# Four chained image blocks on Trainium2: three PSUM banks for the logits and two for the maxima of the second attention, and a new order of the side work

## The chip, the cores and the metric

One Trainium2 chip, 8 cores, the same program on each; every core has 2 of the 16 images and nothing is exchanged. The time is that of the slowest core in device microseconds (us), median of the runs shown. "PE" is TensorE, "DVE" VectorE, "ACT" ScalarE, "POOL" GpSimd, "SP" SyncE, which issues most DMAs.

## What is computed

For x of shape (16, 256, 32, 32) in fp32, four blocks one after the other:

```
# block 0: per channel attention over rows, 128 channels, 32 x 32 each
Q, K, V = conv1x1(x)                     # 256 -> 128 channels
y = softmax(Q_c K_c^T) V_c               # for each image and channel c
x = batchnorm(conv1x1(y)) + x
# block 1: 8 heads of 32 over 1024 positions
q, k, v = w_qkv @ groupnorm32(x)
x = x + w_proj @ (softmax(q k^T) v)
# block 2: linear attention over channels, group norm with 16 groups, GELU
xn = groupnorm16(x); k, v = kv_w @ xn; q = softmax_c(k) / 16; k = softmax_n(k)
x = xn + out_w @ gelu(groupnorm16((k v^T)^T q))
# block 3: upsample by 2 (12 taps), leaky ReLU, downsample by 2
```

## The kernel before, in words

Each core does its images 0 and 1. A work order written out by hand says in which order the side pieces go: `FIRST` (line 71) before the second attention, `AHEAD` (line 86) between the first products for the maxima, `PERIOD` (line 92) inside the attention of either image, and `TAIL` (line 124) behind it. `walk` (line 461) goes through these lists once for each engine, and each engine takes from a piece what belongs to it. A piece is named by step and image: `wr0a.1` is the output product of block 0 for image 1. So the queues of all engines have the same order, and a piece's place in a list is its place in each queue.

**The second attention** (block 1) bounds the work around it. Per image there are 4 units (2 groups of 4 heads, 2 halves of the queries) of 8 key tiles, so 32 steps. A step `n` has two pairs. In each pair PE forms two logit products (`logits`, line 1204, recorded at L1216: 128 keys by 512 queries, one head), ACT takes the exponentials (L1049) into `prob`, and POOL adds them up (L593). The logits need each query's maximum in advance, so PE also forms the products in the other direction (`max_product`, L1238), and DVE reduces each to 128 maxima (L796). These run ahead by 10 halves of a step (`FIRST_MAXIMA`), and by 10 more that are caught up in the first ten steps (`maxima_at`, line 450): in those steps six maxima products stand beside the four logits, in the steps 10 to 53 four, in the last ten none. After pair 0 of a step PE multiplies the weights of the step before with the values (`values`, L1263, bank 4), four heads beside each other. In unit 0 of image 0, where two tiles are taken at once, only two stand beside each other.

PE's order from one values product to the next is therefore: values of step n-1; the pieces of slot 2n; pair 1 of step n, as logits, maxima, logits, maxima (in the first ten steps each maxima twice); the pieces of slot 2n+1; pair 0 of step n+1; values of step n. An even slot stands behind the values, an odd slot between the two pairs. `PERIOD[b]` is keyed by these slots, 0 to 63 per image. DVE and ACT have the pieces in the same places between their reductions and exponentials.

**The banks.** PSUM has 8 banks of 128 x 512 fp32. Logit k goes to bank k % 2 and waits for the exponential of logit k-2. Maxima product k goes to one of the banks 2, 3, 5 and waits for the reduction of product k-3; the first 16 go round over six banks. Banks 6 and 7 are the side pieces', by the table `BANK` (line 146), with the waits of `BANK_FREED` (line 1281).

**Block 0's attention** is 32x32 products, four beside each other (`scores0`, L1363; `values0`, L1375), 64 in a row into one bank. Group norm of block 1 and block 2 has a piece that makes the factors and then applies them to the two channel tiles, tile 0 on DVE (L730), tile 1 on ACT (L1099). Keys and queries are stacked as a high and a low part by DMAs (`stack`, issued at L487 and L489) ahead of the products; the row of maxima goes to the stack by a DMA of its own (L518).

## Time and profile before

| | us |
|---|---|
| median of 3 runs | 511.48 (511.03 to 534.75) |
| the profiled execution, its own time | 508.49 |
| its span on the slowest core (core 7) | 506.7 |
| spans of the 8 cores | 503.4 to 506.7 |
| mean granted clock of TensorE, by core | 0.953 to 0.969 |

The profile is one execution on the slowest core. A span counts from the first to the last instruction. Times in the rows are us from the span's start; "L1216" is line 1216 of the kernel. PE's matrix products are pipelined, so a record of 0.50 us doesn't keep the next one from starting 0.23 us later; the starts are what is to be read.

### The profile page before, as it was taken

How to read it: one execution, taken by the hardware profiler on the slowest of the kernel's cores; microseconds unless marked ns; L12 is line 12 of the kernel's file. 1: busy time of each engine (PE TensorE's matmuls, PEld its weight loads, DVE VectorE, ACT ScalarE, POOL GpSimd, SP SyncE). 2: the span in 40 equal slices, each digit the busy share in tenths (PEclk: the TensorE clock that was granted, in tenths of full speed). 3: DMA queues.
4: the chain of work that ended last, by engine and by line, in shares of the span. 5: the costliest groups of instructions: out<-in, count | busy, mean ns of one | idle time of the engine just before them, and what ended most of it. 6: DMA issues, size and time to landing. Idle time of an engine off the chain costs nothing.

```text
span 506.7 us, 7796 instructions; the slowest of 8 cores (503.4 to 506.7 us)
## 1 busy us (share of the span) xinstructions
PE 462.9 (91%) x3093; PEld 235.3 (46%) x3093; DVE 327.7 (65%) x571; ACT 230.7 (46%) x407; POOL 244.6 (48%) x121
## 2 busy tenths in 40 slices
PE   0989896999999999999999999999999899996794
PEld 0464652744434545544445564444565345662330
DVE  0266844977787996677776967994202698664484
ACT  1311221154446565566554555656885414563141
POOL 6000030067839959949779569599698000000000
PEclk9977897899999999999999999999999999999798
DMA  8500046500500004600360000000000000011002
GB/s 212 179 4 1 3 100 153 124 2 0 124 3 1 2 0 107 144 2 1 89 161 1 1 1 1 3 0 3 0 1 1 1 0 1 0 43 41 0 1 83
DMA packets 10068, 20.20 MB, mean 40 GB/s; under 512 B 2288, under 2 KB 3312, under 8 KB 10032
## 3 DMA queue, kind: packets, MB, share of 16 engines
q1 hardware_dynamic: 9024, 17.65, 13.4%
q0 software_dynamic: 432, 1.18, 1.0%
q10 hardware_dynamic: 576, 0.87, 0.7%
q8 instruction: 24, 0.39, 0.3%
q14 instruction: 12, 0.10, 0.1%
HBM read 4.95 MB, written 2.10 MB: 14 GB/s over the span
## 4 chain that ended last, share of the span: by engine, by line
PE 68%; DVE 14%; issue 10%; DMA 3%; ACT 2%; SPq 2%; POOL 0%; ACTq 0%; POOLq 0%
PE ps L1187 22%; PE ps L1216 13%; PE ps L1263 13%; PE ps L1238 10%; DVE mxh L796 5%; DMA ident<-in_ident 2%; DVE st L674 1%; PE ps L1490 1%; PE ps L1447 1%; PE ps L1273 1%; PE ps L1276 1%; SPq L487 1%; PE ps L1479 1%; PE ps L1363 1%; PE ps L1375 1%
## 5 line engine op out<-in xcount | busy, mean ns | idle before, releaser
L593 POOL TENSOR_TENSOR acc<-acc,prob 128x1024 f32<-128x1024 f32 x81 | 189.8, 2376 | 9.1 <-ACT prob L1049 7.7
L1049 ACT ACTIVATE prob<-ps 128x512 f32<-128x512 f32 x256 | 140.2, 595 | 88.0 <-PE ps L1216 83.0
L796 DVE TENSOR_REDUCE mxh<-ps 128x1 f32<-128x512 f32 x256 | 159.8, 680 | 30.3 <-PE ps L1238 29.7
L1216 PE MATMUL ps<-qs,ks 97*128 97x512 f32 x256 | 117.1, 468 | 1.0 <-ACT prob L1049 0.5
L1238 PE MATMUL ps<-ks,qs 96*128 96x512 f32 x256 | 102.7, 414 | 3.2 <-DVE mxh L796 1.5
L1216 PEld LDWEIGHTS ps<-qs,ks 97*128 97x128 f32 x256 | 47.7, 188 | 69.4 <-ACT prob L1049 52.3
L1263 PE MATMUL ps<-prob,vo 128*32 128x512 f32 x512 | 74.9, 604 | 1.3 <-ACT prob L1049 1.3
L586 POOL TENSOR_TENSOR acc<-prob 128x1024 f32<-128x1024 f32 x16 | 37.7, 2371 | 75.3 <-ACT prob L1049 67.9
L602 POOL TENSOR_TENSOR rstd<-gve,minus_half 128x2 f32<-128x2 f32 x6 | 4.2, 697 | 124.0 <-DVE gve L704 124.0
L1238 PEld LDWEIGHTS ps<-ks,qs 96*128 96x128 f32 x256 | 48.6, 190 | 24.7 <-DVE mxh L796 15.4
L1187 PE MATMUL ps<-stream,wq 128*128 128x512 f32 x48 | 26.3, 705 | 11.4 <-DMA ident<-in_ident 11.4
L1187 PE MATMUL ps<-xn,wqk 128*128 128x512 f32 x64 | 34.8, 683 | 0.5 <-DVE k L748 0.3
L1119 ACT ACTIVATE u<-ps 128x1024 f32<-128x1024 f32 x16 | 15.6, 1023 | 34.8 <-PE ps L1490 31.3
L1187 PE MATMUL ps<-wkv,xn 128*128 128x256 f32 x128 | 29.8, 382 | 0.4 <-ACT xn L1099 0.4
L1078 ACT ACTIVATE hi<-ps,vec 128x512 fp32r<-128x512 f32 x16 | 11.0, 688 | 37.8 <-PE ps L1187 23.5
L1187 PEld LDWEIGHTS ps<-wkv,xn 128*128 128x128 f32 x128 | 23.9, 190 | 6.6 <-issue 2.9
L1263 PEld LDWEIGHTS ps<-prob,vo 128*32 128x32 f32 x512 | 11.8, 108 | 28.5 <-issue 24.8
L785 DVE SCALAR_TENSOR_TENSOR lo<-ps,vec,hi 128x512 fp32r<-128x512 f32 x16 | 11.9, 741 | 16.7 <-ACT hi L1078 16.7
L1187 PEld LDWEIGHTS ps<-stream,wq 128*128 128x128 f32 x48 | 10.4, 224 | 24.0 <-issue 12.4
L1187 PEld LDWEIGHTS ps<-xn,wqk 128*128 128x128 f32 x64 | 13.6, 220 | 14.4 <-issue 12.0
L1187 PE MATMUL ps<-qe,wo 128*128 128x512 f32 x32 | 15.7, 649 | 5.0 <-ACT qe L1168 5.0
L1490 PE MATMUL ps<-qe,up_m 64*128 64x512 f32 x64 | 16.1, 614 | 0.6 <-DVE qe L918 0.6
(150 smaller groups left out, 482.3 us busy)
## 6 DMA issues: line engine op xcount, KB each, us to landing
qs<-hi SPq DMA_DIRECT2D x28, 128.0 KB, 2.4
ks<-hi SPq DMA_DIRECT2D x28, 128.0 KB, 2.3
stream<-in_x SPq DMA_DIRECT2D x4, 512.0 KB, 10.1
out<-xn SPq DMA_DIRECT2D x4, 512.0 KB, 2.6
qs<-lo SPq DMA_DIRECT2D x14, 128.0 KB, 2.4
ks<-lo SPq DMA_DIRECT2D x14, 128.0 KB, 2.3
wqk<-in_wqk SPq DMA_DIRECT2D x1, 512.0 KB, 7.4
wkv<-in_wkv SPq DMA_DIRECT2D x1, 512.0 KB, 9.9
```

What stands on the lines that cost most here:

```text
L586: pool.tensor_tensor(acc[:, total, :], prob[:, before // 2 % PROBS, was, :], prob[:, now, heads, :], ALU.add).then_inc(add_ok.sem, 1)
L593: pool.tensor_tensor(acc[:, total, :], acc[:, total, :], prob[:, now, heads, :], ALU.add)\
L785: dve.scalar_tensor_tensor(out=lo1[:, part, at], in0=ps[:, bank, :], scalar=v("b_qk", k), in1=hi1[:, part, at].bitcast(F32), op0=ALU.add, ...
L796: dve.tensor_reduce(mxh[:, k, e:e + 1], ps[:, max_bank(b, at), :], AX_X, ALU.max, negate=True).then_inc(max_ok.sem, 1)
L1049: act.activation(prob[:, at % PROBS, h, :], ps[:, k % 2, :], ACT.Exp).then_inc(p_ok.sem, 1)
L1078: act.activation(hi1[:, part, hf * HALF:(hf + 1) * HALF], ps[:, bank, :], ACT.Identity, bias=v("b_qk", k)).then_inc(hi1_ok.sem, 1)
L1119: act.activation(u2[i][:, q // 2, q % 2, :, :].rearrange("p a n -> p (a n)"), both(bank), ACT.Prelu, alpha=SLOPE).then_inc(u2_ok.sem, 1)
L1187: ins = pe.matmul(dst, lhsT, rhs, start=(n == 0), stop=(n == len(pairs) - 1))
L1216: pe.matmul(ps[:, k % 2, :], ks[0:STACK + 1, (u // 2) * Q4 + head, s * P:(s + 1) * P], qs[0:STACK + 1, u, head, :], start=True, stop=True) ...
L1238: pe.matmul(ps[:, max_bank(b, k), :], qs[0:STACK, u, head, tile * P:(tile + 1) * P], ks[0:STACK, (u // 2) * Q4 + head, e * HALF:(e + 1) * ...
L1263: ins = pe.matmul(ps[DH * head:DH * head + DH, 4, :], vo[:, tile, (u // 2) * Q4 + head, :], prob[:, (b * STEPS + n) % PROBS, h, :], start= ...
L1490: ins = pe.matmul(ps[:, bank + a, :], up_m[at, :], u1[i][at, half, p * HALF:(p + 1) * HALF], start=True, stop=True)
```

## The change

Six things. (1) The logits go round over the banks 0, 1, 5, so logit k waits for the exponential of logit k-3. (2) The maxima go round over the banks 2 and 3, so product k waits for the reduction of product k-2; the first 16 keep their six banks. (3) The 32x32 products of block 0 come in pieces of 16 matrix products, each with a place of its own in the order. (4) Of the group norms of block 1, image 1, and of block 2, image 0, ACT applies both channel tiles. (5) The side pieces have new places in all four lists, and new banks. (6) `bias.0` (8 one-column products and one small sum) moves from `FIRST` into slot 59 of image 0, `k1b.0` from slot 9 into `AHEAD`, `y0t.1` from `FIRST` into `AHEAD`. Cut to the core (the tables of banks follow from it, `values0` is split as `scores0` is):

```diff
@@ -62,17 +62,20 @@
+QUARTERS = ("", "x", "y", "z")
...
-    "flipq.0", "flipk.0", "l0qa.0", "l0qb.0", "flipv.0", "soft0a.0", "soft0b.0", "soft2a.0", "l0ka.0", "l0kb.0",
-    "flipq.1", "l0va.0", "l0vb.0", "soft1.0", "soft2b.0", "l0qa.1", "y0a.0", "corr0.0", "corr1.0", "y0b.0", "l0qb.1",
-    "av0.0", "prepare.0", "av1.0", "l0ka.1", "l0kb.1", "y0t.0", "wr0a.0", "flipk.1", "wr0b.0", "wr1a.0", "stats1a.0",
...
+    "flipq.0", "l0qa.0", "flipk.0", "l0qb.0", "flipv.0", "l0ka.0", "l0kb.0", "l0va.0", "l0vb.0", "corr0.0",
+    "corr0x.0", "corr0y.0", "corr0z.0", "corr1.0", "soft0a.0", "soft0b.0", "soft2a.0", "corr1x.0", "corr1y.0",
+    "corr1z.0", "soft1.0", "l0qa.1", "soft2b.0", "l0qb.1", "av0.0", "prepare.0", "y0a.0", "av0x.0", "av0y.0",
+    "av0z.0", "l0ka.1", "flipq.1", "av1.0", "av1x.0", "y0b.0", "y0t.0", "av1y.0", "av1z.0", "l0kb.1", "flipk.1",
...
@@ -80,9 +83,13 @@
 AHEAD = {
-    1: ("q1b.0",), 4: ("k1a.0",), 7: ("joinf.0", "v0a.0", "v0b.0"), 8: ("rowmaxf.0",), 9: ("v1a.0",),
+    1: ("q1b.0",), 3: ("v0a.0",), 7: ("k1a.0", "joinf.0", "v0b.0", "rowmaxf.0", "y0t.1"), 8: ("k1b.0", "v1a.0"),
 }
@@ -91,25 +98,27 @@
 PERIOD = (
     {
-        3: ("wr0a.1", "wr0b.1"), 4: ("join0.0", "rowmax0.0"), 9: ("k1b.0",), 14: ("join1.0", "rowmax1.0"),
-        15: ("diva0.0", "sum0.0", "divb0.0"), 16: ("stats1a.1", "raw0.0"), 25: ("divc0.0",),
-        27: ("wr1a.1", "join2.0", "divd0.0"), 30: ("rowmax2.0", "wr1b.1"), 31: ("stats1b.1", "v1b.0"),
-        33: ("raw1.0", "norm1a.1"), 34: ("norm1b.1",), 35: ("diva1.0", "divb1.0", "divc1.0", "sum1.0", "q0a.1"),
-        37: ("q0b.1", "divd1.0"), 39: ("k0a.1", "k0b.1"), 41: ("v0a.1",), 43: ("v0b.1", "join3.0"),
-        44: ("rowmax3.0",), 47: ("raw2.0",), 48: ("sum2.0",), 49: ("diva2.0",), 50: ("divb2.0",), 57: ("q1a.1",),
-        59: ("join0.1",), 60: ("rowmax0.1", "divc2.0"), 61: ("q1b.1",), 62: ("divd2.0",), 63: ("k1a.1",),
+        4: ("join0.0",), 6: ("rowmax0.0",), 7: ("wr0a.1",), 9: ("wr0b.1",), 11: ("stats1a.1",), 13: ("wr1a.1",),
+        14: ("join1.0", "rowmax1.0"), 15: ("raw0.0", "sum0.0", "diva0.0"), 17: ("wr1b.1",), 18: ("divb0.0",),
+        24: ("stats1b.1",), 25: ("v1b.0", "divc0.0"), 27: ("join2.0",), 29: ("rowmax2.0", "divd0.0"),
+        31: ("norm1a.1",), 32: ("raw1.0",), 35: ("sum1.0", "norm1b.1", "diva1.0"),
+        36: ("divb1.0", "divc1.0", "divd1.0", "q0a.1", "q0b.1", "k0a.1"), 37: ("k0b.1",), 41: ("v0a.1",),
+        43: ("join3.0",), 45: ("rowmax3.0",), 49: ("raw2.0", "q1a.1"), 50: ("diva2.0", "sum2.0"), 51: ("divb2.0",),
+        56: ("divc2.0",), 57: ("divd2.0",), 59: ("join0.1", "bias.0"), 60: ("rowmax0.1",), 61: ("q1b.1",),
+        62: ("k1a.1", "v0b.1"), 63: ("proj0a.0",),
     },
     {
-        1: ("diva3.0", "k1b.1", "divb3.0", "raw3.0", "sum3.0"), 3: ("proj0a.0",), 5: ("divc3.0",), 8: ("proj1a.0",),
-        9: ("v1a.1", "divd3.0"), 11: ("proj0b.0", "stats2a.0", "proj1b.0", "join1.1", "stats2b.0"), 12: ("v1b.1",),
-        13: ("rowmax1.1",), 14: ("norm2a.0",), 16: ("raw0.1", "sum0.1", "norm2b.0"), 19: ("kk0.0",), 21: ("kk1.0",),
-        27: ("join2.1", "kk2.0"), 28: ("diva0.1", "divb0.1", "rowmax2.1", "rmax0.0"), 29: ("kk3.0",),
-        32: ("raw1.1", "rmax1.0"), 33: ("kmax0.0", "qe0.0", "sum1.1", "kmax1.0"), 35: ("divc0.1",), 39: ("divd0.1",),
-        40: ("diva1.1",), 44: ("kmaxT.0", "join3.1"), 45: ("ksub0.0", "kmaxS.0", "rowmax3.1"),
-        47: ("vv0.0", "kexp0.0"), 48: ("raw2.1", "vv1.0"), 49: ("qe1.0", "vv2.0"), 50: ("sum2.1",), 51: ("vv3.0",),
-        53: ("ksub1.0", "divb1.1", "divc1.1", "divd1.1"), 54: ("kexp1.0",), 55: ("ctx0a.0", "qn0.0"),
-        57: ("ctx1a.0",), 58: ("qn1.0",), 59: ("qT0a.0", "ctx0b.0", "qT0b.0"), 60: ("ctx1b.0", "qT1a.0"),
-        61: ("stats3a.0", "qT1b.0", "o20a.0", "diva2.1", "divb2.1", "o20b.0", "o21a.0"), 62: ("o21b.0",),
+        1: ("diva3.0", "sum3.0", "divb3.0", "raw3.0"), 2: ("divc3.0",), 3: ("divd3.0", "proj1a.0"), 5: ("proj0b.0",),
+        7: ("stats2a.0", "k1b.1"), 11: ("join1.1", "proj1b.0"), 12: ("rowmax1.1",), 13: ("v1a.1", "stats2b.0"),
+        15: ("norm2a.0",), 17: ("sum0.1", "raw0.1", "norm2b.0"), 19: ("v1b.1", "diva0.1"), 20: ("divb0.1",),
+        22: ("divc0.1",), 23: ("vv0.0",), 25: ("kk0.0",), 27: ("kk1.0", "join2.1"), 28: ("divd0.1",),
+        29: ("rowmax2.1",), 32: ("kk2.0",), 33: ("sum1.1", "raw1.1"), 39: ("kk3.0",), 43: ("join3.1",),
+        44: ("diva1.1", "divb1.1"), 45: ("rmax0.0",), 46: ("rowmax3.1", "qe0.0"), 47: ("vv1.0", "kmax0.0"),
+        49: ("raw2.1", "divc1.1", "kmax1.0", "qe1.0", "kmaxT.0", "vv2.0", "kmaxS.0"),
+        50: ("kexp0.0", "sum2.1", "rmax1.0", "ksub0.0"), 51: ("vv3.0",), 52: ("kexp1.0",), 53: ("ctx0a.0",),
+        56: ("ksub1.0",), 57: ("qn0.0", "qn1.0", "ctx0b.0", "divd1.1", "ctx1a.0", "qT0a.0"), 58: ("ctx1b.0",),
+        59: ("stats3a.0", "stats3b.0", "qT0b.0", "qT1a.0"), 60: ("qT1b.0",),
+        61: ("o20a.0", "o20b.0", "diva2.1", "divb2.1", "divc2.1", "o21a.0", "o21b.0", "divd2.1"),
     },
 )
@@ -118,17 +127,19 @@
-    "stats3b.0", "divc2.1", "norm3a.0", "divd2.1", "norm3b.0", "diva3.1", "sum3.1", "proj0a.1", "divb3.1", "proj1a.1",
...
-    "kmaxT.1", "vv3.1", "ksub0.1", "ksub1.1", "kmaxS.1", "wd0.0", "hd10.0", "kexp0.1", "kexp1.1", "hd11.0", "ctx0a.1",
-    "qn0.1", "ctx0b.1", "ctx1a.1", "qn1.1", "ctx1b.1", "qT0a.1", "stats3a.1", "qT0b.1", "qT1a.1", "wd1.0",
...
+    "norm3a.0", "sum3.1", "norm3b.0", "proj0a.1", "diva3.1", "gelu.0", "divb3.1", "proj1a.1", "divc3.1", "divd3.1",
...
+    "o21a.1", "o21b.1", "norm3a.1", "norm3b.1", "wd1.0", "z0a.1", "z0b.1", "zt0.1", "z1a.1", "z1b.1", "wu00.1",
+    "gelu.1", "wu01.1", "zt1.1", "hu00.1", "hu01.1", "hu02.1", "wu10.1", "hu03.1", "wu11.1", "hd00.1", "hd01.1",
...
@@ -411,11 +426,15 @@
                  (avg16, consts["avg16"]), (up_w, filters["up_w"]), (up_m, filters["up_m"]), (dn_m, filters["dn_m"])]
         PREP_V = 8
         PREP_P = 5
-        MAX_BANKS = (2, 3, 5)
+        MAX_BANKS = (2, 3)
+        LOGIT_BANKS = (0, 1, 5)
         UNIT0_BANKS = (2, 3, 5, 0, 1, 4)
         def max_bank(b, k):
-            return UNIT0_BANKS[k % 6] if b == 0 and k < 2 * NT else MAX_BANKS[k % 3]
+            return UNIT0_BANKS[k % 6] if b == 0 and k < 2 * NT else MAX_BANKS[k % 2]
+        def logit_bank(b, k):
+            return LOGIT_BANKS[(b * STEPS * Q4 + k) % 3]
         def by_pairs(b, u):
@@ -967,10 +986,8 @@
                     variances(0, i)
                 elif name == "norm1b":
                     factors(0, i, "gn1_scale", "gn1_bias")
-                    if i:
-                        dve.wait_ge(v1_mm.sem, v1_mm(i - 1, 4))
-                    apply_norm(0, xn1, stream[i], xn1_ok)
+                    if i == 0:
+                        apply_norm(0, xn1, stream[i], xn1_ok)
                 elif name in ("q0a", "q0b", "k0a", "k0b", "q1a", "q1b", "k1a", "k1b"):
                     low(i, int(name[1]), int(name[0] == "k"), part, bank)
                 elif name == "bias":
@@ -984,7 +1001,8 @@
                     variances(1, i)
                 elif name == "norm2b":
                     factors(1, i, "gn2_scale", "gn2_bias")
-                    apply_norm(1, xn2[i], stream[i], xn2_ok)
+                    if i:
+                        apply_norm(1, xn2[i], stream[i], xn2_ok)
                 elif name.startswith("kk"):
                     keys_in(i, digit, bank)
                 elif name in ("kmax0", "kmax1"):
@@ -1046,7 +1064,7 @@
                             act.wait_ge(add_ok.sem, adds_through(old, was))
                     k = Q4 * n + h
                     act.wait_ge(s_mm.sem, s_mm(b, k + 1))
-                    act.activation(prob[:, at % PROBS, h, :], ps[:, k % 2, :], ACT.Exp).then_inc(p_ok.sem, 1)
+                    act.activation(prob[:, at % PROBS, h, :], ps[:, logit_bank(b, k), :], ACT.Exp).then_inc(p_ok.sem, 1)
             def unit_out(b, u):
@@ -1096,8 +1114,9 @@
                 act.wait_ge(gn_v[n].sem, gn_v[n](i, 10 if n == 0 else 8))
                 if n == 0 and i:
                     act.wait_ge(v1_mm.sem, v1_mm(i - 1, 4))
-                act.activation(dst[:, 1, :], src[:, 1, :], ACT.Identity, scale=ga[:, n, 1:2], bias=gb[:, n, 1:2])\
-                    .then_inc(ok.sem, 1)
+                for ct in range(0 if n + i == 1 else 1, CT):
+                    act.activation(dst[:, ct, :], src[:, ct, :], ACT.Identity, scale=ga[:, n, ct:ct + 1],
+                                   bias=gb[:, n, ct:ct + 1]).then_inc(ok.sem, 1)
             def q_normalise(i, m):
                 act.wait_ge(qrec_ok.sem, qrec_ok(i, 1))
@@ -1207,13 +1226,11 @@
                 s, of = part_of(b, n, h // 2)
                 head = 2 * of + h % 2
                 k = Q4 * n + h
-                if k >= 2:
-                    pe.wait_ge(p_ok.sem, p_ok(b, k - 1))
-                elif b:
-                    pe.wait_ge(p_ok.sem, p_ok(b - 1, STEPS * Q4 + k - 1))
+                if b or k >= 3:
+                    pe.wait_ge(p_ok.sem, p_ok(b, k - 2))
                 if s == 0 and h % 2 == 0 and (h == 0 or by_pairs(b, u)):
                     pe.wait_ge(row_in.sem, row_in(b, u + 1) if of or not by_pairs(b, u) else row_in(0, 0))
-                pe.matmul(ps[:, k % 2, :], ks[0:STACK + 1, (u // 2) * Q4 + head, s * P:(s + 1) * P],
+                pe.matmul(ps[:, logit_bank(b, k), :], ks[0:STACK + 1, (u // 2) * Q4 + head, s * P:(s + 1) * P],
                           qs[0:STACK + 1, u, head, :], start=True, stop=True).then_inc(s_mm.sem, 1)
             def max_product(b, m, pair, e):
@@ -1231,10 +1248,8 @@
                 if b == 0 and k < 2 * NT:
                     if k >= 6:
                         pe.wait_ge(max_ok.sem, max_ok(b, k - 5))
-                elif k >= 3:
-                    pe.wait_ge(max_ok.sem, max_ok(b, k - 2))
-                elif b:
-                    pe.wait_ge(max_ok.sem, max_ok(b - 1, STEPS * Q4 - (1, 0, 2)[k]))
+                else:
+                    pe.wait_ge(max_ok.sem, max_ok(b, k - 1))
                 pe.matmul(ps[:, max_bank(b, k), :], qs[0:STACK, u, head, tile * P:(tile + 1) * P],
                           ks[0:STACK, (u // 2) * Q4 + head, e * HALF:(e + 1) * HALF],
                           start=True, stop=True).then_inc(max_mm.sem, 1)
@@ -1352,29 +1369,35 @@
                 pe.matmul(ps[:, bank, 0:1], ident[:, :], ident[:, 0:1], start=True, stop=True)
-            def scores0(j, hf, bank):
-                if hf == 0:
+            def scores0(j, hf, quarter, bank):
+                if hf == 0 and quarter == 0:
                     pe.wait_ge(l0_sb.sem, l0_sb(j, 6))
                     pe.wait_ge(tr0.sem, tr0(j, 2))
-                one_column(bank)
-                for c in range(16 * hf, 16 * hf + 16):
+                if quarter == 0:
+                    one_column(bank)
+                first = 16 * hf + 4 * quarter
+                for c in range(first, first + 4):
                     for r in range(Q4):
                         at = slice(32 * r, 32 * r + 32)
                         ins = pe.matmul(ps[at, bank, 32 * (c % 16):32 * (c % 16) + 32],
                                         qT0[j][at, :, c], kT0[j][at, :, c], start=True, stop=True)
-                ins.then_inc(corr0.sem, 1)
...
@@ -1529,9 +1552,9 @@
-                    scores0(i, digit, bank)
+                    scores0(i, int(name[4]), QUARTERS.index(name[5:]), BANK[f"{name[:5]}.{i}"])
-                    values0(i, digit, bank)
+                    values0(i, int(name[2]), QUARTERS.index(name[3:]), BANK[f"{name[:3]}.{i}"])```
```

## Rows read from the trace of the kernel before

**Rows 1.** The page, busy time of each engine, its share of the span, and instructions.
```profile
PE 462.9 (91%) x3093; PEld 235.3 (46%) x3093; DVE 327.7 (65%) x571; ACT 230.7 (46%) x407; POOL 244.6 (48%) x121
```

**Rows 2.** Stretches: PE, PEld, DVE, ACT, POOL busy, granted clock, DMA share, GB/s.
```profile
220.00:240.00 20.00, 20.00 (x94) 8.84 (x96) 15.67 (x27) 13.12 (x25) 17.94 (x8) 1.00 0.00 1
460.00:480.00 20.00, 12.00 (x27) 5.12 (x25) 9.54 (x23) 5.71 (x6) 0.69 (x1) 0.83 0.07 26
```

**Rows 3.** Timeline of one step without side work: start, us, engine, line.
```profile
213.05 1.06 PE L1263 MATMUL ps<-prob,vo 128*32 128x512 f32 x8
214.04 0.50 PE L1216 MATMUL ps<-qs,ks 97*128 97x512 f32 x1
214.38 0.40 PE L1238 MATMUL ps<-ks,qs 96*128 96x512 f32 x1
214.58 1.08 ACT L1049 ACTIVATE prob<-ps 128x512 f32<-128x512 f32 x2 [0.97 <-PE ps L1216]
214.81 2.48 DVE L796 TENSOR_REDUCE mxh<-ps 128x1 f32<-128x512 f32 x4 [0.84 <-PE ps L1238]
215.23 0.50 PE L1216 MATMUL ps<-qs,ks 97*128 97x512 f32 x1
216.05 0.39 PE L1238 MATMUL ps<-ks,qs 96*128 96x512 f32 x1
216.37 1.06 PE L1263 MATMUL ps<-prob,vo 128*32 128x512 f32 x8
```

**Rows 4.** Timeline of PE, two values products with side work in the odd slot between.
```profile
188.51 1.06 PE L1263 MATMUL ps<-prob,vo 128*32 128x512 f32 x8
193.30 1.06 PE L1263 MATMUL ps<-prob,vo 128*32 128x512 f32 x8
```

**Rows 5.** The chain that ended last, in order of time: that side work.
```profile
190.71 1.72 PE ps L1187 x4
```

**Rows 6.** Timeline of a step of unit 0, with six maxima products.
```profile
131.86 3.68 DVE L796 TENSOR_REDUCE mxh<-ps 128x1 f32<-128x512 f32 x6 [0.77 <-PE ps L1238]
133.80 0.49 PE L1238 MATMUL ps<-ks,qs 96*128 96x512 f32 x1
134.23 1.91 PE L1263 MATMUL ps<-prob,vo 128*32 128x512 f32 x8
139.21 1.91 PE L1263 MATMUL ps<-prob,vo 128*32 128x512 f32 x8
```

**Rows 7.** Timeline of weight loads and PE: a step without maxima; a wait for DVE.
```profile
365.02 1.06 PE L1263 MATMUL ps<-prob,vo 128*32 128x512 f32 x8
368.13 1.07 PE L1263 MATMUL ps<-prob,vo 128*32 128x512 f32 x8
331.95 0.19 PEld L1238 LDWEIGHTS ps<-ks,qs 96*128 96x128 f32 x1 [1.10 <-DVE mxh L796]
```

**Rows 8.** Groups of instructions by line: busy us, mean ns of one, idle before.
```profile
L593 POOL TENSOR_TENSOR acc<-acc,prob 128x1024 f32<-128x1024 f32 x81 | 189.8, 2376 | 9.1 <-ACT prob L1049 7.7
L1099 ACT ACTIVATE xn<-stream,gb,ga 128x1024 f32<-128x1024 f32 x4 | 5.0, 1238 | 7.2 <-DVE gb L723 7.1
L769 DVE STREAM_TRANSPOSE qe<-k 128x1024 f32<-128x1024 f32 x1 | 2.0, 2042 | 0.0
L870 DVE TENSOR_REDUCE cmx<-k 128x128 f32<-128x1024 f32 x4 | 7.7, 1966 | 0.0
```

**Rows 9.** Timeline ahead of the second attention and at its first logit.
```profile
23.43 0.69 ACT L1063 ACTIVATE xn<-ps,vec 128x512 f32<-128x512 f32 x1 [1.03 <-PE ps L1187]
25.16 2.03 PE L1363 MATMUL ps<-kT,qT 32*32 32x32 f32 x128
102.05 0.50 PE L1216 MATMUL ps<-qs,ks 97*128 97x512 f32 x1 [0.40 <-DMA qs<-srow]
```

**Rows 10.** Timeline of PE behind the last group norm, and its last product.
```profile
471.84 8.72 PE L1187 MATMUL ps<-qe,wo 128*128 128x512 f32 x16 [5.00 <-ACT qe L1168]
501.17 1.09 PE L1510 MATMUL ps<-k,dn_m 64*32 64x512 f32 x16 [2.60 <-DVE k L926]
```

114 lines of the change are left out of this document (60 added, 54 removed), and 63 rows, old and new, of tables (BANK, FIRST, TAIL).

## The prediction, made before any run of the changed kernel

> **What bounds the kernel now.** I read the page first: PE is busy for 462.9 of 506.7 us, DVE for 327.7, POOL for 244.6 [rows 1]. Then the stretches of 20 us: inside the second attention (about 102 to 396) PE has no idle time that the view counts, at full clock, while DVE has 15.7 and POOL 17.9 of 20 us [rows 2]. But a record of a matrix product overlaps the next, so "busy" hides waits; they are to be seen in the starts of the timeline.
>
> A step without side work lasts 3.32 us from one values product to the next (213.05 to 216.37) [rows 3]. Take its first logit, at 214.04, as zero. A product follows the one before after 0.23; one whose weight load had to wait costs its follower 0.11 more, so 0.34 (214.04 to 214.38). ACT begins the first exponential at 0.54 and takes 0.54 for each of two; the third logit needs that bank and starts at 1.19, where the first exponential ended at 1.08 and 0.11 goes by for the signal. The values product takes 0.99 of PE, and stands 0.32 behind the last product. A step with side work between the pairs lasts 4.79 [rows 4], of which that work is 1.72 [rows 5], so 3.07 without it: there the logit waits are covered. The present two banks therefore cost a bare step 0.25. DVE begins a reduction 0.43 behind the start of its product, does four in 2.48, 0.62 each, and is then idle for 0.84 [rows 3].
>
> In the ten catch-up steps DVE sets the pace: six reductions in 3.68, 0.61 each, the last product at 133.80 right behind the third of them (131.86 + 3 x 0.613 = 133.70), 0.43 later the values product, and a period of 4.98 [rows 6]. A step without maxima lasts 3.11 [rows 7]. POOL has two additions of 2.37 in six of a unit's eight steps [rows 8], 28.4 us per unit of some 37: it has room.
>
> **The change part by part.** All sums are against the profiled execution, 508.5 us with a span of 506.7; the median of the runs shown is 511.5, and I add that offset of 3.0 at the end.
>
> *Maxima on two banks, steps 10 to 53.* The same step by the new waits. First logit 0, maxima 0.34, logit 0.57, maxima 0.81; the third logit needs no exponential of this step now, so 1.04. The third maxima product would start at 1.27 but needs the first reduction: 0.34 + 0.43 + 0.62 = 1.39, with 0.12 for the signal 1.51. The logit behind it 1.85 (its weight load was late), the fourth maxima product behind the second reduction, 2.01 + 0.11 = 2.12; values at 2.12 + 0.43 = 2.55, next logit 3.54. That is 3.54 against 3.32, 0.47 above the 3.07. One stall is exchanged for a larger: the reduction lasts 0.62 and an exponential 0.54, and behind the late product there is nothing left to take up the time. Side work of half a microsecond in the odd slot covers all of it. By the lists 25 of the 44 steps have no such work before, 23 after. Before 25 x 0.25 = 6.3, after 23 x 0.47 = 10.8: +4.5. Bounds: 0 if DVE started a reduction 0.2 earlier than in rows 3, +10 if every step paid 0.22.
>
> A rule to weigh: the Trainium skill, Perfetto Trace Analysis, section Matmuls, says that independent groups should go round over different PSUM banks so that the other engines' reading overlaps the next matmuls. This case's trace agrees on both sides (0.25 us lost per bare step by the logits, and no wait of the maxima there). By the rule alone a bank moved from one to the other would be worth nothing, +0; the sum above goes by the rows.
>
> *Maxima on two banks, the ten catch-up steps.* Before, three products stand ready when the values product (1.84 of PE in unit 0) starts, and DVE works through it. With two, DVE runs out. By the new waits: maxima 0.34, 0.57; third 1.50, fourth 2.11, logit 2.45, fifth 2.72, logit 3.06, sixth behind the fourth reduction, 0.77 + 4 x 0.613 + 0.11 = 3.33; values 3.76, next first logit 5.60. So 5.60 against 4.98, one reduction more per step: 10 x 0.62 = 6.2. Four single output products (`wr`, 0.86, half of [rows 5]), which stood elsewhere, are now in odd slots of these steps, each covers 0.3: -1.2; the sums in slot 15 cover 0.4. +4.6; bounds +2 and +7.
>
> *Logits on three banks, last ten steps.* No maxima product there, so the third bank counts in full. But only three of these steps are bare (as [rows 7]); ACT needs 4 x 0.54 and the values product follows, some 2.4 for 3.11: 3 x 0.7 = -2.1; bounds 0 and -4.
>
> *Both halves of a norm on ACT.* ACT has 1.24 more in one piece, twice [rows 8]; until it is done no exponential starts. PE has three logits, the values and the sums of slot 35 ahead. I take 0.4 each, +0.8; bounds 0 and 2.5. DVE's part falls away where it has room: 0.
>
> *FIRST.* The first small product starts at 25.16; what it needs is done at 23.43 + 0.69 = 24.12 [rows 9], and with `l0qa.1` behind it instead of ahead it can start at 24.3: -0.9. `bias.0` leaves this stretch and goes to an odd slot; there it costs PE the same again, and the stall that it covers is counted above (slot 59 is not among the 23): 0. Two products instead of one now stand before the first `av`, which waits for DVE and ACT; I take -0.5 of it, an estimate. The pieces of 16 add no instruction; 0 by themselves. -1.4; bounds +2 and -4.
>
> *AHEAD.* `k1b.0` costs 1.5 less in its old slot and 1.7 more here, partly in time that DVE sets anyway, and the row of maxima is sent one half earlier, which takes away the 0.40 before the first logit [rows 9]; `joinf` now stands behind the low part of `k1a.0`, +1.0. Together -0.4. `y0t.1`, 2.04 on DVE [rows 8], moves out of a stretch where DVE was idle into one where it is not: +0.7 of it counts. SP has the stack of `k1b.0` (4 heads, 12 DMAs) behind the row's DMA, so the row isn't delayed. +0.3; bounds -2 and +3.
>
> *TAIL.* PE stands idle for 5.0 us behind the last norm and then runs 16 products in 8.72 [rows 10]; the stretch has a clock of 0.83 [rows 2]. `wd1.0`, 1.1 us as its twin of image 1 [rows 10], moves into that gap: -1.0, and -0.5 for pieces of the first image's norm that now lie inside the attention. Bounds +1 and -3.
>
> Sum: 4.5 + 4.6 - 2.1 + 0.8 - 1.4 + 0.3 - 1.5 = +5.2, so 513.7 for such an execution and 516.7 by the median. A measurement of this kernel tells a difference from about 2%, 10.2 us: that is, no change.
>
> **The rivals.**
>
> *The maxima don't bind (not slower).* If DVE follows its products closely enough, or the new places put side work where the stalls were, only the logit waits go. For it: the logits are what PE waits for in rows 3, and the third logit's wait is the repeating one. Against it: DVE's 0.43 + 0.62 + 0.12 is 1.17 behind a product, and the order gives it 0.93. Price: -6.3 in the bare steps, -2.1, +0.8, -1.4, +0.3, -1.5 = -10.2, so 501.3; half of its chance lies beyond 2%. The Trainium skill, Perfetto Trace Analysis, section Optimization Strategy, takes a gap that repeats on the engine that should be saturated as a sign of too few buffers for the next tile; by that sentence the third logit bank would be the cure and this rival the result. The trace agrees that the gap repeats (0.15 us before the third logit of each bare step).
>
> *Even.* The new places give back what the banks take: the sum without the 9.1 of the maxima, halved: about 512.
>
> *DVE falls behind (slower).* With one product ready instead of two, each DVE piece longer than its 1.07 of idle time per step stops PE at the next maxima product. Before, such a wait is there only behind the two longest pieces together (2 x 1.97 [rows 8], then 1.10 idle [rows 7]). Some 20 pieces of 1.2 to 2.0 (norm statistics, maxima of the keys) lie inside the 54 steps; it decides when more than half of them cost 0.6 each: +6 to +12 on top, 524 to 528. Against it: DVE is only 78% busy there, and many of these pieces stand behind the values product, where DVE waits.
>
> *The clock.* More short waits of PE could bring it to the lower of its two levels (1.2 for 2.4 GHz). In the rows the granted clock stays at 1.00 through the attention with its present waits [rows 2], and falls in the stretch that holds the wait of 5.0 [rows 10]. At the lower level for a tenth of the 295 us it would be some +15: 531. The Trainium skill, TensorE: Matmul & The Clock Gate, section A second HAM failure mode, tells of such a kernel, with short idles from going round over PSUM banks; the trace so far speaks against it here.
>
> **How the numbers follow.** My sum 0.42 (its own range 511.5 to 521.5), maxima don't bind 0.17, even 0.21, DVE behind 0.17, clock 0.03. The range takes in the first rival's figure and half of the third's: 502 to 525. Below 501.3 half of the first rival and a little of the even case: 0.10. Above 521.7 most of the DVE case, the clock and the top of mine: 0.19. Between them 0.71.
>
> **What would show it.** Right: values to values 3.5 us in bare steps and 5.6 in unit 0, the weight load of L1238 waiting for L796 in each (before 0 in bare steps), that of L1216 no longer for L1049; steps without maxima at 2.4. First small product at 24.3. Wrong: 3.1 in bare steps (first rival); steps of 4 and more with DVE without a gap (third); a clock under 1.00 between 100 and 390 (fourth). The forecast is wrong as a whole if the attention from first logit to last values product is shorter than the present 294 us.

## The result and the profile after

The changed kernel takes 515.19 us, the kernel before beside it 511.03: a ratio of 1.009, 95% interval 1.0062 to 1.0118. By the bound of 2% that is no change, by the interval it is slower by a little under 1%. Its profiled execution took 515.7 us, with a span of 513.9. The forecast was 516.7, no change.

The page's row of engines, which answers to [rows 1], and then the stretch that answers to the first of [rows 2] and one that takes in nearly all of the second attention (columns as there):

```profile
PE 470.7 (92%) x3093; PEld 237.1 (46%) x3093; DVE 331.6 (65%) x569; ACT 233.7 (45%) x409; POOL 244.5 (48%) x121
```

```profile
220.00:240.00 20.00, 19.67 (x99) 8.38 (x98) 14.48 (x24) 11.70 (x22) 12.80 (x6) 1.00 0.00 1
```

```profile
101.00:396.00 295.00, 288.59 (x1378) 141.69 (x1377) 201.19 (x353) 168.08 (x312) 226.24 (x98) 1.00 0.12 28
```

These say little by themselves: DVE and POOL do the same work in a span that is longer, PE shows 0.33 of idle time in 20 us where it showed none, and the clock is 1.00 through the attention. The timeline says what happened. A step without side work, which answers to [rows 3] (start, us, engine, line; PEld is the weight load, and its bracket is what it waited for):

```profile
164.57 1.06 PE L1278 MATMUL ps<-prob,vo 128*32 128x512 f32 x8
165.56 0.19 PEld L1233 LDWEIGHTS ps<-qs,ks 97*128 97x128 f32 x1 [0.84 <-ACT prob L1067]
165.56 0.50 PE L1233 MATMUL ps<-qs,ks 97*128 97x512 f32 x1
...
165.90 0.40 PE L1253 MATMUL ps<-ks,qs 96*128 96x512 f32 x1
...
166.14 0.40 PE L1233 MATMUL ps<-qs,ks 97*128 97x512 f32 x1
...
166.33 2.57 DVE L815 TENSOR_REDUCE mxh<-ps 128x1 f32<-128x512 f32 x4 [0.97 <-PE ps L1253]
166.37 0.40 PE L1253 MATMUL ps<-ks,qs 96*128 96x512 f32 x1
...
166.61 0.40 PE L1233 MATMUL ps<-qs,ks 97*128 97x512 f32 x1
167.08 0.19 PEld L1253 LDWEIGHTS ps<-ks,qs 96*128 96x128 f32 x1 [0.51 <-DVE mxh L815]
167.08 0.50 PE L1253 MATMUL ps<-ks,qs 96*128 96x512 f32 x1
...
167.68 0.19 PEld L1253 LDWEIGHTS ps<-ks,qs 96*128 96x128 f32 x1 [0.30 <-DVE mxh L815]
167.68 0.50 PE L1253 MATMUL ps<-ks,qs 96*128 96x512 f32 x1
...
168.11 1.06 PE L1278 MATMUL ps<-prob,vo 128*32 128x512 f32 x8
```

From 164.57 to 168.11 is 3.54. With the first logit (165.56) as zero the products start at 0.34, 0.58, 0.81, 1.05, then 1.52 and 2.12, and the values product at 2.55. The third logit no longer waits; the third and the fourth maxima product wait for a reduction. (The 0.84 in front of a first logit is only the time of the values product itself.) Where a bank is taken behind its reader, what counts is the reader's end: 0.43 from the product's start to DVE's, 0.62 of reduction, 0.12 for the signal.

The first catch-up step, which answers to [rows 6], and the products without maxima, which answer to [rows 7], both from the timeline of PE:

```profile
106.97 1.91 PE L1278 MATMUL ps<-prob,vo 128*32 128x512 f32 x8
108.81 0.50 PE L1233 MATMUL ps<-qs,ks 97*128 97x512 f32 x1
109.15 0.63 PE L1253 MATMUL ps<-ks,qs 96*128 96x512 f32 x2
109.62 0.40 PE L1233 MATMUL ps<-qs,ks 97*128 97x512 f32 x1
110.33 1.10 PE L1253 MATMUL ps<-ks,qs 96*128 96x512 f32 x2 [0.31 <-DVE mxh L815]
...
111.62 0.50 PE L1253 MATMUL ps<-ks,qs 96*128 96x512 f32 x1
...
112.22 0.50 PE L1253 MATMUL ps<-ks,qs 96*128 96x512 f32 x1
112.65 1.91 PE L1278 MATMUL ps<-prob,vo 128*32 128x512 f32 x8
```

```profile
355.79 1.07 PE L1278 MATMUL ps<-prob,vo 128*32 128x512 f32 x8
356.79 0.96 PE L1233 MATMUL ps<-qs,ks 97*128 97x512 f32 x3
357.97 0.49 PE L1233 MATMUL ps<-qs,ks 97*128 97x512 f32 x1 [0.22 <-ACT prob L1067]
358.46 1.07 PE L1278 MATMUL ps<-prob,vo 128*32 128x512 f32 x8
```

5.68 for 4.98, and 2.67 for 3.11: where no maxima product is left, three logits now run in a row, and the fourth waits for the first exponential. The view of waits sums it up; first two rows of the changed kernel, then the same two of the kernel before (us in total, times, longest):

```profile
PEld ps L1233 <- ACT prob L1067: 40.9, 52, 0.8
PEld ps L1253 <- DVE mxh L815: 34.4, 85, 0.8
```

```profile
PEld ps L1216 <- ACT prob L1049: 52.3, 94, 0.8
...
PEld ps L1238 <- DVE mxh L796: 15.4, 37, 1.3
```

There are 42 fewer waits of a logit (most of those left are the 0.84 of a values product) and 48 more of a maxima product. Ahead of the attention, what answers to [rows 9]:

```profile
24.48 2.02 PE L1382 MATMUL ps<-kT,qT 32*32 32x32 f32 x128
```

```profile
101.38 0.40 PE L1233 MATMUL ps<-qs,ks 97*128 97x512 f32 x1
```

And PE behind the last norm, which answers to [rows 10]; `wd1.0` (472.31) now stands ahead of what is left of the gap:

```profile
472.31 1.09 PE L1533 MATMUL ps<-k,dn_m 64*32 64x512 f32 x16
477.29 10.21 PE L1206 MATMUL ps<-qe,wo 128*128 128x512 f32 x16 [3.89 <-ACT qe L1187]
```

For a comparison of whole stretches I cut the timeline of PE at the same five products in every kernel: first PE product, first logit, first values product (V0), the tenth (V9), the 54th (V53), the last (V63), PE's end. Within the attention all eight cores agree to 0.3 us, except where a row has a star; outside of it they differ by up to 3, so the column ahead of the first logit gives the median of the cores (or the range), and the last column the range. All in us.

```
                                       to 1st  to    V0 to  V9 to  V53 to  V63 to
                                       logit   V0    V9     V53    V63     end
before                                 89.8    4.34  48.8   191.5  48.87   106.6-107.7
changed                                88.8    5.60  54.05  194.8  46.70   104.3-106.8
difference, medians of the cores       -1.0    +1.3  +5.3   +3.3   -2.2    -2.2
difference, means of the cores         -0.2    +1.3  +5.3   +3.3   -2.2    -1.8
e1, e3 old order, maxima 2 banks       89.5    5.1*  54.7*  198.5* 48.87   106.6-109.0
e2 new order, maxima 3, logits 2       89.1    4.73  49.6*  191.05 47.67   104.4-106.4
e4 new order, maxima 2, logits 2       -       5.59  55.3*  195.7  47.68   104.5-106.2
e5 new order, five banks shared        89.1    4.73  48.5   187.8  46.75   104.3-106.8
e6 old order, five banks shared        -       4.31  48.1   189.75* 48.87  106.6-110.6
e7 changed, half the columns           85-87.5 4.40  48.9   186.15 46.70   104.6-106.3
e8 changed, wd1.0 earlier              -       5.60  54.0   194.8  46.70   105.5-107.9
e9 changed, norms half on DVE          88.6    5.60  54.0   194.7  46.70   104.2-106.8
e10 changed, y0t.1 in FIRST            91.3    5.60  54.0   194.8  46.70   104.4-106.7
e11 e5 with both                       91.5    4.73  48.5   187.45 46.75   104.3-106.8
* on some cores 0.5 to 1.5 longer
```

The first column can't carry a term of 1 us: its cores lie between 88.1 and 90.6 before and between 88.4 and 91.7 after.

### The profile page after: what moved, and what is told of

Read it like the earlier page. It is cut to its first block, busy times and chain, and to the rows that moved or that the text cites. A ratio compares the mean times of both kernels' runs of the same rounds, so it can differ in the third digit from the quotient of the medians.

```text
span 513.9 us, 7799 instructions; the slowest of 8 cores (508.8 to 513.9 us)
## 1 busy us (share of the span) xinstructions
PE 470.7 (92%) x3093; PEld 237.1 (46%) x3093; DVE 331.6 (65%) x569; ACT 233.7 (45%) x409; POOL 244.5 (48%) x121
## 3 DMA queue, kind: packets, MB, share of 16 engines
q0 software_dynamic: 432, 1.18, 1.0%
## 4 chain that ended last, share of the span: by engine, by line
PE 68%; DVE 15%; issue 10%; DMA 2%; ACT 2%; SPq 2%; POOL 0%; ACTq 0%; POOLq 0%; DVEq 0%
PE ps L1206 22%; PE ps L1278 13%; PE ps L1253 12%; PE ps L1233 11%; DVE mxh L815 6%; DMA ident<-in_ident 2%; PE ps L1513 1%; PE ps L1470 1%; PE ps L1288 1%; PE ps L1291 1%; DVE st L693 1%; SPq L506 1%; DVE qe L937 1%; PE ps L1382 1%; PE ps L1502 1%
## 5 line engine op out<-in xcount | busy, mean ns | idle before, releaser
L815 DVE TENSOR_REDUCE mxh<-ps 128x1 f32<-128x512 f32 x256 | 163.8, 684 | 41.7 <-PE ps L1253 41.2
L1233 PE MATMUL ps<-qs,ks 97*128 97x512 f32 x256 | 113.7, 457 | 0.8 <-ACT prob L1067 0.7
L1253 PE MATMUL ps<-ks,qs 96*128 96x512 f32 x256 | 108.8, 436 | 5.9 <-DVE mxh L815 3.2
L1206 PE MATMUL ps<-qe,wo 128*128 128x512 f32 x32 | 17.5, 704 | 4.2 <-ACT qe L1187 4.2
L1206 PEld LDWEIGHTS ps<-wv,xn 128*128 128x128 f32 x128 | 15.7, 193 | 2.1 <-issue 1.7
```

The costliest lines, as they stand in the source:

```text
L815: dve.tensor_reduce(mxh[:, k, e:e + 1], ps[:, max_bank(b, at), :], AX_X, ALU.max, negate=True).then_inc(max_ok.sem, 1)
L1206: ins = pe.matmul(dst, lhsT, rhs, start=(n == 0), stop=(n == len(pairs) - 1))
L1233: pe.matmul(ps[:, logit_bank(b, k), :], ks[0:STACK + 1, (u // 2) * Q4 + head, s * P:(s + 1) * P], qs[0:STACK + 1, u, head, :], start=True, ...
L1253: pe.matmul(ps[:, max_bank(b, k), :], qs[0:STACK, u, head, tile * P:(tile + 1) * P], ks[0:STACK, (u // 2) * Q4 + head, e * HALF:(e + 1) * ...
```

## The experiments

The theory: PE is held by the time from a product to its reader's end, on whichever ring of banks is too short for it. The maxima lose more than the logits gain, and the new order has a value of its own. The rivals: the maxima don't bind and the loss is the new order's; or the last ten steps alone decide.

In kernels e1 to e6, and in e11, the banks come from a table, made by a walk over PE's order: each product takes the bank of its ring that was used longest ago, and waits for the reader of the product that had it. The rings are given for maxima, for logits, and for the logits behind the last maxima product. The first 16 maxima keep their six banks.

**e1 and e3: the old order with two banks for the maxima.** Applied to the kernel before:

```diff
-MAX_BANKS = (2, 3, 5)            # logits: k % 2
+MAX_RING, LOGIT_RING, END_RING = (2, 3), (0, 1, 5), (0, 1)   # e1
+MAX_RING, LOGIT_RING, END_RING = (2, 3), (0, 1), (0, 1)      # e3
```

> The order of the side work as before, only the banks changed: logits on three, maxima on two. Theory (the two maxima banks set the pace): steps of unit 0 with six maxima products 5.68 us from values to values in place of 4.98, bare steps 3.54 in place of 3.33, last ten steps 2 us shorter in sum; 521 us, ratio 1.019 to the kernel before. Rival (the new places of the side work cost the time, not the banks): 511 us, bare steps 3.3.

> The order of before, maxima on two banks, logits on two, one bank unused. Theory: the third logit bank is worth nothing while maxima products are formed, so bare steps 3.54 as with three; only the last ten steps differ, by 2 us; 523 us, ratio 1.023. Rival (both rings cost, and add up): bare steps 3.7 or more, 528 us.

Measured: e1 525.65 us, ratio 1.0255 (1.0207 to 1.0303); e3 526.54, 1.0273 (1.0242 to 1.0305). In both, bare steps of 3.54 and catch-up steps of 5.67. Up to V53 the two can't be told apart: in this order the third bank of the logits is worth nothing while the maxima have two. Both came out slower than I had expected, by 4.7 and 3.5 us. Against the kernel before, the stretches grew by 0.8, 5.9 and 7.0. Of the last, 19 bare steps account for 4.0 (3.54 for 3.33); the other 3.0 lie in steps with side work, which I had taken as covered: behind a piece in the even slot, say, the step is 5.26 for 5.05. And the expected 2 us in the last ten steps didn't come: in e1 the logits go back to two banks there, because side pieces of the old order hold bank 5. I had overlooked that; it isn't a finding on the third bank.

**e2 and e4: the new order with two banks for the logits.** Applied to the changed kernel:

```diff
-MAX_BANKS = (2, 3)
-LOGIT_BANKS = (0, 1, 5)
+MAX_RING, LOGIT_RING, END_RING = (2, 3, 5), (0, 1), (0, 1)   # e2
+MAX_RING, LOGIT_RING, END_RING = (2, 3), (0, 1), (0, 1)      # e4
```

> The order of the changed kernel, with the banks of before: logits on two, maxima on three. Theory: bare steps 3.33 and 4.98 again, the last ten steps 2 us longer than in the changed kernel; 506 us, ratio 0.990 to before, so the new order by itself is a gain of 5 us. Rival (the new places cost the time): 515 us or more.

> The changed kernel with its logits on two banks, maxima on two, one bank unused. Theory: values to values as in the changed kernel (3.54, 5.68) until the maxima end, the last ten steps 48.9 in place of 46.7 us; 517.4 us, ratio 1.012 to before. Rival (the third logit bank is worth 0.25 us in each bare step): 522 us.

Measured: e2 509.09 us, ratio 0.9933 (0.9907 to 0.9958): the new order by itself is faster than before by 0.7%, clear of the interval though under the bound of 2%, and by less than expected. Inside the attention it is only 0.4 shorter than before, with `k1b.0` (1.7 us of PE) gone from there and `bias.0` (0.9) come; behind it the kernel is 1.3 shorter, by the means of the cores. e4 519.22, 1.0136 (1.0098 to 1.0173). From e2 to the changed kernel only the banks differ: +0.9, +4.5, +3.8, -1.0, in all +8.2 inside the attention. From e4 to it only the third logit bank: -1.2 (one step alone, where an ACT piece stands ahead of the exponentials: 7.44 to 6.18), -0.9 (again two steps: one behind a norm on ACT, 5.49 to 5.01, and the first without maxima between its last logits, 3.10 to 2.67), and -1.0 in the last ten. Bare steps are 3.54 in both. So of the 2.2 that the last ten steps are shorter 1.0 are the bank's. The other 1.2 (48.87 to 47.67) are no saving: `vv0.0`, 8 products that take 1.73 us of PE, moved from slot 47 of image 1 to slot 23, so out of this stretch and into the one before.

**e5 and e6: the same five banks, shared.** Logits and maxima go round over all five, in the new order and in the old:

```diff
+MAX_RING, LOGIT_RING, END_RING = (0, 1, 2, 3, 5), (0, 1, 2, 3, 5), (0, 1, 5)   # e5, new order
+MAX_RING, LOGIT_RING, END_RING = (0, 1, 2, 3, 5), (0, 1, 2, 3, 5), (0, 1)      # e6, old order
```

> The order of the changed kernel; logits and maxima share the five banks 0, 1, 2, 3, 5 in the order of PE, each product waiting for whatever was read from its bank five products before; after the last maxima the logits have three. By the waits of a bare step both rings go free (the sixth product needs the first exponential, the seventh the first reduction): 3.07 us in bare steps. In the catch-up steps three maxima products stand ready again: 4.98. Theory: 502 us, ratio 0.980 to before. Rival (sharing makes each engine wait for the other's reader): bare steps 3.3 or more, 509 us or more.

> The same sharing of five banks in the order of before, the logits on two banks after the last maxima as before. Theory: bare steps 3.07 in place of 3.33 (25 of them), the rest as before: 506 us, ratio 0.988. Rival: no change, 511 us.

Measured: e5 503.29 us, ratio 0.9831 (0.9802 to 0.986), faster than both kernels, by 1.7% than the one before; e6 508.52, 0.9949 (0.9926 to 0.9972), 2.5 us short of what I expected: its bare steps are 3.18 too, there are 19 of them and not 25, and two steps around the last maxima products got longer (3.58 for 3.33, 3.55 for 3.10). A bare step of e5, from the timeline, with the one wait that is left in front of the third maxima product:

```profile
155.88 1.06 PE L1310 MATMUL ps<-prob,vo 128*32 128x512 f32 x8
156.88 0.19 PEld L1269 LDWEIGHTS ps<-qs,ks 97*128 97x128 f32 x1 [0.84 <-DVE mxh L846]
156.88 0.50 PE L1269 MATMUL ps<-qs,ks 97*128 97x512 f32 x1
...
158.06 0.19 PEld L1285 LDWEIGHTS ps<-ks,qs 96*128 96x128 f32 x1 [0.18 <-ACT prob L1098]
158.16 0.39 PE L1285 MATMUL ps<-ks,qs 96*128 96x512 f32 x1
...
158.40 0.50 PE L1269 MATMUL ps<-qs,ks 97*128 97x512 f32 x1
...
158.74 0.39 PE L1285 MATMUL ps<-ks,qs 96*128 96x512 f32 x1
...
159.06 1.07 PE L1310 MATMUL ps<-prob,vo 128*32 128x512 f32 x8
```

3.18, where I had expected 3.07. From the first logit: the third maxima product takes that logit's bank, free at 1.18 behind its exponential, and starts at 1.28 instead of 1.52; the fourth logit takes the bank of the first maxima product, free at 1.51, and starts at 1.52, nearly its turn; the last product follows after 0.34, since the logit's weight load began only with the logit itself, and that 0.11 is the difference to 3.07. Each product waits for the reader of the fifth product back, of whichever kind, not for that of the second of its own. Catch-up steps are back at 4.99.

**e7: reductions over half the columns.** Left out: each maximum is taken over 256 of the 512 columns.

```diff
-dve.tensor_reduce(mxh[:, k, e:e + 1], ps[:, max_bank(b, at), :], AX_X,
+dve.tensor_reduce(mxh[:, k, e:e + 1], ps[:, max_bank(b, at), 0:HALF // 2], AX_X,
```

> The changed kernel, but each reduction reads 256 of the 512 columns of its product, so it leaves out half of the maximum. Theory (the reduction between two maxima products sets the step): a reduction of some 0.35 us ends before the next but one product is due, bare steps 3.07 and steps of unit 0 about 4.4, 494 us. Rival (PE's own products or the exponentials set the steps): bare steps stay at 3.5.

Measured in one run: 497.08 us. The row of the reductions (duration min/median/max in ns):

```profile
L815 DVE TENSOR_REDUCE mxh<-ps x256: 362/424/427, 85.0 to 337.4; 128x1 f32<-128x256 f32 x128
```

With two banks and 0.42 for 0.68 us of reduction (the record of one; in a row each takes 0.62) the bare step is 3.15 and the attention loses all that the banks had cost, and more. So two banks are enough when their reader is quick. This run takes load off DVE as well as latency; that the load isn't what held the bare steps is seen in e5, where the reductions are whole and the step is 3.18. The catch-up steps are 5.01, not the 4.4 that I expected. The rows of one of them show the reason:

```profile
110.05 0.63 PE L1253 MATMUL ps<-ks,qs 96*128 96x512 f32 x2
...
111.03 0.52 PEld L1253 LDWEIGHTS ps<-ks,qs 96*128 96x128 f32 x2 [0.56 <-DVE mxh L815]
...
112.05 0.19 PEld L1253 LDWEIGHTS ps<-ks,qs 96*128 96x128 f32 x1 [0.39 <-DVE mxh L815]
```

A pair of products, 0.98 until its first bank is free, the next pair, 1.02 again: even a reduction of 0.42 is waited for, as 0.43 + 0.42 + 0.12 = 0.97 has nothing but one logit (0.23) and the pair itself to hide it.

**e8: `wd1.0` ahead of `stats3b.1`**, so that the gap behind the last norm is whole again:

```diff
-... "o20a.1", "stats3b.1", ... "norm3b.1", "wd1.0", ...
+... "o20a.1", "wd1.0", "stats3b.1", ... "norm3b.1", ...
```

> The changed kernel with the piece wd1.0 ahead of the last norm's statistics again, as in the kernel before, and not in the gap behind them. Theory of the prediction: +1.0 us, 516.2, ratio 1.010 to before, and the 16 products behind the gap in 8.7 us. Rival (filling the gap moves only the stretch of low clock): no change, 515 us, ratio 1.008.

Measured: 517.62 us, ratio 1.0116 (1.0088 to 1.0144); the interval overlaps the changed kernel's, so the medians don't decide. The stretches do. PE's idle time behind the norm is 4.91 again, for 3.89:

```profile
479.77 9.81 PE L1206 MATMUL ps<-qe,wo 128*128 128x512 f32 x16 [4.91 <-ACT qe L1187]
```

The 16 products take 9.81 in this row and 8.5 to 10.1 over the eight cores, and not 8.7; why is said below. Cores 0 and 5 can be compared: there these products take 8.5 in both kernels, and V63 to the end is 105.5 for 104.3. So the place of `wd1.0` is worth 1.2, near the theory's 1.0.

**e9: half of every norm on DVE again.**

```diff
-                    if i == 0:
-                        apply_norm(0, xn1, stream[i], xn1_ok)
+                    if i:
+                        dve.wait_ge(v1_mm.sem, v1_mm(i - 1, 4))
+                    apply_norm(0, xn1, stream[i], xn1_ok)
...
-                for ct in range(0 if n + i == 1 else 1, CT):
+                for ct in range(1, CT):
```

> The changed kernel, with DVE and ACT applying one channel tile each of every norm again, as before the change. My theory (each of the two pieces of 1.24 us on ACT costs PE 0.4, together 0.8): about 0.8 us less than the changed kernel, so 514.4, ratio 1.007; values to values, slots 31 to 41 of image 0 and 13 to 19 of image 1, shorter by 0.4 each, all else the same. The rival (the norm on ACT alone is covered by the products that stand ahead, while on DVE it would stand in the way of a reduction, since the maxima have one product ready and not two): 515.2 or more, ratio 1.009 to 1.011.

Measured: 514.83 us, ratio 1.0052 (1.0033 to 1.0071). That looks like my theory, and isn't: the stretches inside the attention differ from the changed kernel's by 0.1 in all (one step of 5.01 became 4.87), those outside by less than the cores differ among themselves. The 0.8 isn't there; the norms on ACT cost 0.1. The ratios of two sessions differ by more than this effect.

**e10: `y0t.1` at the end of `FIRST`.**

```diff
-"y0b.1", "q1a.0", "av1z.1",
+"y0b.1", "q1a.0", "av1z.1", "y0t.1",
...
-7: ("k1a.0", "joinf.0", "v0b.0", "rowmaxf.0", "y0t.1")
+7: ("k1a.0", "joinf.0", "v0b.0", "rowmaxf.0")
```

> The changed kernel, with y0t.1 (2.07 us of DVE) back at the end of FIRST, where DVE had idle time. My theory (0.7 of its 2.04 us counts in AHEAD): first logit 0.7 us sooner behind the first small product, 514.5 us, ratio 1.007. The rival (FIRST's end is bound by DVE as well): no difference, 515.2, ratio 1.009. A further chance: the first six-product stretch, 5.60 from first logit to first values product, loses part of the 1.26 that it has more than before, since DVE comes to it less late.

Measured: 517.74 us, ratio 1.0105 (1.0079 to 1.0132); the first logit comes about 2 us later (2.5 between the medians of the cores, 1.8 between the means), not 0.7 sooner. Timeline of DVE and PE on core 0:

```profile
83.86 0.75 DVE L804 SCALAR_TENSOR_TENSOR lo<-ps,vec,hi 128x512 fp32r<-128x512 f32 x1 [1.83 <-ACT hi L1096]
...
84.53 1.97 DVE L788 STREAM_TRANSPOSE qe<-k 128x1024 f32<-128x1024 f32 x1
...
87.10 1.39 PE L1253 MATMUL ps<-ks,qs 96*128 96x512 f32 x2 [2.56 <-DVE mxh L815]
88.28 3.62 PE L1206 MATMUL ps<-wv,xn 128*128 128x128 f32 x16
```

In the new order the first maxima products are already there when `y0t.1` ends, so it stands in front of their reductions and PE waits for it. But this isn't the place that it had in the kernel before: there `y0t.1` stands ahead of `q1a.0` in the list, here behind it. Before, DVE was still idle for 3.98 between the transpose and the small piece of `q1a.0` (`lo`):

```profile
86.24 0.75 DVE L785 SCALAR_TENSOR_TENSOR lo<-ps,vec,hi 128x512 fp32r<-128x512 f32 x1 [3.98 <-ACT hi L1078]
```

In the new order 1.83 of idle time is left ahead of `lo` (the first row above), with the transpose behind it and not in it. So the gap has shrunk, and e10 doesn't use what is left of it; `y0t.1` ahead of `q1a.0`, where it would have most of its 1.97 in that gap, wasn't run. My expectation took DVE's idle time from the old trace. The stretches that follow, of 2 us each (PE busy, PEld, DVE, ACT, POOL, clock, DMA share, GB/s), show a second price:

```profile
86.00:88.00 2.00, 0.90 (x2) 0.59 (x3) 2.00 (x4) 0.00 (x0) 0.00 (x0) 0.61 0.00 0
88.00:90.00 2.00, 2.00 (x10) 1.90 (x10) 2.00 (x4) 0.00 (x0) 0.00 (x0) 0.50 0.00 0
```

The clock is at half for a stretch between the first maxima product and the first logit on all eight cores of e10, on three of the changed kernel and on six of the kernel before.

**e11: e5 with the edits of e9 and e10.**

> The new order with the five banks shared by logits and maxima as in the experiment with 503.29 us, and with the edits of the two runs beside it. If their effects add up and each is as in my theory, 503.3 - 0.8 - 0.7 = 501.8, ratio 0.980; if the norms are covered and y0t.1 gives nothing, 503.3, ratio 0.983. With shared banks the rival of the norms (DVE's piece stops PE) should be weaker, since the maxima may run further ahead: steps of 3.18 us stay.

Measured: 504.12 us, ratio 0.9837 (0.9808 to 0.9866), no better than e5. Its stretches add up as the two runs say: 2.1 to 2.4 more ahead of the first logit, 0.35 less inside the attention. The second is one step (5.27 to 4.87): where the maxima no longer hold PE, the norm on ACT alone can be seen. The fastest of the kernels that leave nothing out is e5.

## Why the prediction held, and where its steps were off

*Maxima on two banks, bare steps: right in mechanism, and near in size.* 3.54 was forecast and measured, product by product. The step from lists to numbers was loose: 19 bare steps before and 21 after, where I had 25 and 23. The trace of before shows the 19 directly; I had read them from the order in the code. With the right counts the term is 21 x 0.47 - 19 x 0.25 = +5.1. The whole stretch did less than that: V9 to V53 grew by 3.3, and its side work by 1.0 (1.7 us of `wr` left it, 0.9 of `bias.0` and 1.7 of `vv0.0` came), so its stalls grew by about 2.3, where +4.5 and +0.8 for the norms stood. The steps that aren't bare had some 3 us of stalls before and almost none after. That is what the "even" rival said of the new places, and my sum had nothing for it.

*Catch-up steps: the term that was mis-sized.* +4.6 was forecast; V0 to V9 grew by 5.3, with as much side work in it as before, and the stretch from the first logit to V0 by 1.3, together 6.5. Three parts of it. The maxima products ahead of V0 wait in the same way, which I didn't reckon at all; by e2 0.9 of the 1.3 are the banks', the rest the order's. The step is 5.68 and not 5.60. And the side work covers 1.0 and not 1.6 more than before: the `wr` pieces do cover 0.36 of their 0.86 each (6.18 with one, 5.68 without), a little over the 0.3 forecast, but pieces of the kernel before covered something as well (6.44 - 4.98 = 1.46 for 1.72). The bounds (+2 to +7) held.

*Logits on three banks, last ten steps: the sum right by luck.* -2.1 forecast, -2.2 measured; 1.0 is the bank's (e4, 1.4 with the step just ahead of V53), and 1.2 is `vv0.0` moved out of the stretch. Steps without maxima came down by 0.43 each, to 2.67 and not to 2.4: the fourth logit still waits for the first exponential, and the values product stands 0.49 behind it. A term half as large as forecast and a piece that I hadn't followed happened to add up to it.

*Norms on ACT: +0.8 forecast, 0.1 measured* (e9). In the changed order nearly all of it is hidden; with the shared banks, where the maxima hold PE less, it is 0.35 (e11).

*FIRST and AHEAD: -1.1 forecast, not resolved.* The first logit is 1.0 sooner behind PE's first product by the medians of the cores and 0.2 by their means. The first small product came 0.68 sooner in the rows, for the forecast 0.9, and 1.0 by the means of the cores. In `AHEAD` the terms written down, +1.7 - 1.5 - 0.4 + 1.0, make +0.8; the -0.4 that I set took 1.2 of `k1b.0` as hidden, with no row for it. `y0t.1` in `AHEAD` was booked at +0.7; e10 shows only that its new place is better by about 2 than the one behind `q1a.0`. What it costs in `AHEAD` against its old place, where it ran in idle time, stays open.

*TAIL: -1.5 forecast, -2.2 by the medians and -1.8 by the means*, with a spread over the cores as large as the term. The gap behind the norm is 3.89 for 5.00, as forecast, but the 16 products behind it take 10.21 for 8.72 in the rows. That is the core and not the change. The clock falls to half ahead of these products and comes back in them; first two stretches of 2 us of the changed kernel's core, then one of the kernel before (columns as above):

```profile
472.00:474.00 2.00, 1.38 (x18) 0.47 (x18) 0.74 (x5) 0.00 (x0) 0.69 (x1) 0.82 0.00 0
...
482.00:484.00 2.00, 2.00 (x4) 0.73 (x4) 0.00 (x0) 0.00 (x0) 0.00 (x0) 0.62 0.00 0
```

```profile
474.00:476.00 2.00, 2.00 (x4) 0.73 (x4) 0.49 (x1) 0.00 (x0) 0.00 (x0) 0.73 0.00 0
```

On this core of the changed kernel the clock is low from 473.28 to 483.52, for 10.2 us; on the core shown of the kernel before from 468.26 to 475.09, for 6.8. Both lengths are in both kernels: 6.8 on five cores after and on seven before, 10.2 on three after and on one before. With 6.8 the 16 products take 8.5 to 8.8 after and 8.6 to 8.9 before, and V63 to the end is 104.3 to 104.5 for 106.6 to 106.9, so -2.3; with 10.2 it is 105.8 to 106.8 for 107.7. Why a core has the one or the other is open.

Sum: -1.0 + 6.5 + 3.3 - 2.2 - 2.2 = +4.4, for a forecast of +5.2 and a measured +4.2 between the medians of the runs. The catch-up steps took 1.9 more than forecast and the rest gave back 2.7. By the means of the cores the same sum is +5.7, and the two profiled executions, each timed by its slowest core, lie 7.2 apart. So the mechanism was right, and that 516.7 came within 1.5 of 515.19 is in part luck: terms missed by up to 3 us, in both directions.

*The rivals.* That the maxima don't bind is refuted by e1, e3 and by e7 from the other side. That DVE falls behind through its long pieces isn't seen: 3.54 repeats with them between. The clock is 1.00 from 101 to 396. "Even" doesn't hold as a time, since inside the attention the banks cost 8.2 in the new order and 13.7 in the old, but half of what it says is so: the new places do give back something, in the steps that aren't bare and in `TAIL`.

The rule quoted ahead, that a gap repeating on the engine that should be saturated may mean too few buffers (the Trainium skill, Perfetto Trace Analysis, section Optimization Strategy), pointed to the logits. The runs agree that the gap was one of buffers: the third bank took it away. But a bank taken from the reader that is slower made a larger gap there, and the trade cost 8.2 us inside the attention. The other one, to rotate independent groups over different PSUM banks (the Trainium skill, Perfetto Trace Analysis, section Matmuls), is what e5 does in full: one rotation for both kinds, and 503.29 us.
